# Gated output bias: added by VectorE between the bands in place of accumulating transfers, and the exponentials moved ahead of the first value copy

**Profile.** How to read it: one execution, slowest core, us unless ns; L and a number is a source line. 1 busy time by engine, 2 the same in 40 slices (tenths; PEclk the granted TensorE clock), 3 DMA queues, 4 the chain that set the end, 5 groups by cost and what they waited for, 6 DMA issues and landing times.

```text
span 493.8 us, 10541 instructions
## 1 busy us (share of the span) xinstructions
PE 468.7 (95%) x3706; PEld 364.3 (74%) x3706; DVE 269.2 (55%) x605; ACT 263.1 (53%) x519; POOL 158.2 (32%) x250
## 2 busy tenths in 40 slices
PE   8999969989899999999999999999999999999892
PEld 6675746666566666678988989898989989876561
DVE  4976849987569997655333332333333332315654
ACT  2655324456448798775455455546464455545430
POOL 2350400388401787541121120211121120007772
PEclk9999989999999999999999999999999999999997
DMA  8924892064113696450111111111121111013454
GB/s 291 318 77 143 205 247 76 1 191 145 50 44 84 179 293 172 152 161 23 44 54 35 54 55 54 35 54 54 44 56 33 55 54 44 13 44 96 139 150 127
DMA packets 32560, 51.23 MB, mean 104 GB/s; under 512 B 4604, under 2 KB 16924, under 8 KB 32512
## 3 DMA queue, kind: packets, MB, share of 16 engines
q1 hardware_dynamic: 24768, 36.59, 23.4%
q0 software_dynamic: 7184, 13.56, 11.1%
q10 hardware_dynamic: 560, 0.41, 0.3%
HBM read 37.79 MB, written 10.66 MB: 98 GB/s over the span
## 4 chain that ended last, share of the span: by engine, by line
PE 67%; DVE 17%; DMA 5%; POOL 3%; ACT 3%; issue 3%; SPq 0%; POOLq 0%; DVEq 0%; ACTq 0%
PE ps L862 20%; PE ps L845 19%; PE ps L761 10%; PE ps L781 10%; DVE hs L1325 3%; PE ps L796 2%; ACT hs L1021 2%; DVE xres L1296 2%; DVE stats L1120 2%; DVE xres L1467 2%; DMA wr<-crow_d 2%; PE ps L626 1%; PE ps L643 1%; POOL rt L537 1%; DVE wr L1199 1%
## 5 line engine op out<-in xcount | busy, mean ns | idle before, releaser
L1325 DVE SCALAR_TENSOR_TENSOR hs<-ps,hs 128x512 f16<-128x512 f32 (+1 forms) x156 | 99.9, 641 | 187.4 <-ACT hs L1021 187.3
L1018 ACT ACTIVATE ps<-ps 128x512 f32<-128x512 f32 (+1 forms) x156 | 85.2, 546 | 103.3 <-PE ps L761 56.5
L845 PE MATMUL ps<-rt,wr 128*128 128x256 f16 (+1 forms) x1104 | 117.3, 257 | 1.7 <-DVE rt L1493 1.3
L1021 ACT ACTIVATE hs<-ps 128x512 f16<-128x512 f32 (+1 forms) x156 | 87.1, 559 | 55.3 <-PE ps L862 49.4
L862 PE MATMUL ps<-wr,hs 128*128 x936 | 116.6, 273 | 0.0
L845 PEld LDWEIGHTS ps<-rt,wr 128*128 x1104 | 94.7, 98 | 14.0 <-issue 4.2
L862 PEld LDWEIGHTS ps<-wr,hs 128*128 128x128 f16 x936 | 90.3, 98 | 10.1
L529 POOL DMA_INDIRECT rt<-yn_d,gidx x39 | 37.6, 965 | 159.9 <-PE ps L796 152.8
L517 POOL DMA_INDIRECT tok_d<-tok,place x32 | 36.9, 1153 | 39.1 <-DVE place L1424 29.7
L761 PE MATMUL ps<-xt,wr 128*128 128x512 f16 x192 | 46.4, 379 | 2.1 <-DVE xt L1319 1.9
L781 PE MATMUL ps<-ws,hs 128*128 128x256 f16 x384 | 46.4, 273 | 1.7 <-DVE xres L1467 1.3
(11 more groups left out here) (227 smaller groups left out, 429.8 us busy)
## 6 DMA issues: line engine op xcount, KB each, us to landing
stage<-in_W SPq DMA_DIRECT2D x48, 256.0 KB, 3.6
wr<-in_W SPq DMA_DIRECT2D x32, 256.0 KB, 3.9
yslot_d<-stage SPq DMA_DIRECT2D x16, 256.0 KB, 2.1
xres<-in_x SPq DMA_DIRECT2D x4, 512.0 KB, 8.3
wr<-in_ctxT SPq DMA_DIRECT2D x4, 512.0 KB, 8.9
xres<-wr POOLq DMA_DIRECT2D x4, 512.0 KB, 12.1
yn_d<-wr POOLq DMA_DIRECT2D x4, 512.0 KB, 4.6
out_y<-xres SPq DMA_DIRECT2D x3, 512.0 KB, 3.5
```

What stands on the lines that cost most here:

```text
L845: last = mm(ps[:, n % RH, f * cols:(f + 1) * cols], wtile(w, a, k, (FU * g + f) * P, P), xst[:, j % RR, c, k, 0:cols], start=(m == 0), sto ...
L1018: act.activation(ps[:, n % RH, 0:cols], ps[:, n % RH, 0:cols], ACT.Gelu, scale=1.0 / (SC * SC)).then_inc(s.g_ready, 1)
L1021: act.activation(hs[:, n % RH, 0, 0:cols], ps[:, n % RH, 0:cols], ACT.Copy, scale=SC).then_inc(s.hi_done, 1)
L1325: v.scalar_tensor_tensor(out=hs[:, n % RH, 1, 0:cols], in0=ps[:, n % RH, 0:cols], scalar=SC, in1=hs[:, n % RH, 0, 0:cols], op0=ALU.mult, o ...
```

**Old kernel.**

- time, median of 3 runs: 494.96 us (494.83 to 498.47)
- the profiled execution: 495.58 us, span 493.8 us
- PE, DVE, ACT, POOL busy: 95%, 55%, 53%, 32%
- chain that ended last: PE 67%, DVE 17%, DMA 5%, POOL 3%, ACT 3%
- accumulating transfers `xres<-wr`, L499: 4, 512 KB each, 12.1 us to landing (median)
- VectorE operation of 128x512, L1325: 641 ns mean
- mean traffic: 104 GB/s, queue q0 (software_dynamic) 13.56 MB

**Task.**

```python
def xattn(queries, keys, values, ...):       # n_heads = 8, L = 512
    q = (queries @ Wq.T + bq); k = (keys @ Wk.T + bk); v = (values @ Wv.T + bv)
    corr = irfft(rfft(q) * conj(rfft(k)))    # over the rows
    mean_value = corr.mean(axis=(1, 2))
    _, index = top_k(mean_value.mean(axis=0), 6)
    weights = softmax(mean_value[:, index])
    agg = sum(take(v, (pos + index[i]) % L) * weights[:, i] for i in range(6))
    return agg @ Wo.T + bo
x = x + tanh(g_xattn) * xattn(layernorm(x), ctx, ctx, ...)
x = x + tanh(g_ffn) * ffn(layernorm(x))      # ffn: x + shared experts + routed experts
```

**Modification.**

- `valuebias` moves from behind the last sum of the bands to a place between the third pair of z products and the first band product, into another bank.
- The gate's tanh is taken at ScalarE's start. VectorE forms the gated bias behind the last row statistics, and adds it to `xres` in four operations of 128x1024 (`biased`), among the evacuations of the bands. The four transfers on GpSimd are gone.
- ScalarE does the exponentials before `uhalf(0)`, VectorE the diagonal before `uevac(0)`.
- Four warming products in place of six; four weight pieces are split one unit later.

```diff
@@ gpsimd
-            pool.wait_ge(s.gb_ready, 1)
-            for b in range(B):
-                tb = slice(b * TB, (b + 1) * TB)
-                pool.dma_start(xres[:, tb, :], bob.rearrange("p (a d) -> p a d", a=1).to_broadcast([P, TB, D]),
-                               accum_op=ALU.add).then_inc(res_in[b], 16)
@@ tensor
-            for i in range(6):
+            for i in range(4):
                 mm(ps[:, 3, 0:2 * P], warm[:, 0:P], warm[:, :], start=True, stop=True)
...
             def valuebias():
+                pe.wait_ge(s.w2_in, 16 * 2)
                 pe.wait_ge(s.bvb_ready, 1)
                 for o in range(KD):
-                    last = mm(ps[:, 7, 0:D], bvb[:, o, :], wo[:, o, :], start=(o == 0), stop=(o == KD - 1))
+                    last = mm(ps[:, 3, 0:D], bvb[:, o, :], wo[:, o, :], start=(o == 0), stop=(o == KD - 1))
                 last.then_inc(s.ubias_done, 1)
...  bandjob
-                if b < 2:
+                if b == 0:
                     pe.wait_ge(s.zbias_ready, 1)
+                elif b == 1:
+                    pe.wait_ge(s.gb_ready, 1)
...  ujob
-                    if q >= 2:
-                        pe.wait_ge(s.gb_ready, 1)
...
             zjobs(2)
+            valuebias()
             bandjob(0)
...
             gsumjob(B - 1).then_inc(s.gsum_done, 1)
-            valuebias()
@@ scalar
             act.copy(zbias, ps[:, 2, 0:2]).then_inc(s.zbias_ready, 1)
+            act.wait_ge(s.b_in, 16)
+            act.activation(gates[:, 2:4], graw, ACT.Tanh).then_inc(s.gate_done, 1)
...
             bandhalf(B - 1)
-            act.wait_ge(s.b_in, 16)
-            act.activation(gates[:, 2:4], graw, ACT.Tanh).then_inc(s.gate_done, 1)
...
-            uhalf(0)
             act.wait_ge(s.exp_req, 1)
             act.activation(crow[:, P - 1:SKEW - 1], cm, ACT.Exp, bias=sml[:, 1:2], scale=1.0 / D, accum_out=sml[:, 2:3]).then_inc(s.crow_ready, 1)
+            uhalf(0)
@@ vector
             norm(3)
+            v.wait_ge(s.ubias_done, 1)
+            v.wait_ge(s.small_in, 16)
+            link(v.tensor_tensor(bob, bob, ps[:, 3, 0:D], ALU.add))
+            v.wait_ge(s.gate_done, 1)
+            link(v.tensor_scalar(bob, bob, gates[:, 2:3], None, ALU.mult))
+            v.sem_inc(s.gb_ready, 1)
+
+            def biased(b):
+                if b:
+                    v.wait_ge(s.xn_ready, b * TB - TB // 2)
+                    v.wait_ge(s.xn_more, TB // 2)
+                tb = slice(b * TB, (b + 1) * TB)
+                v.tensor_tensor(xres[:, tb, :], xres[:, tb, :], bob.rearrange("p (a d) -> p a d", a=1).to_broadcast([P, TB, D]),
+                                ALU.add).then_inc(s.res_ready, 1)
+
             bandevac(0)
             for b in range(2, B):
                 zevac(2 * b)
                 zevac(2 * b + 1)
                 xntevac(2 * b)
                 xntevac(2 * b + 1)
+                biased(2 * b - 4)
+                if b == 2:
+                    biased(1)
                 bandevac(b - 1)
+            biased(3)
             bandevac(B - 1)
...
-            v.wait_ge(s.ubias_done, 1)
-            link(v.tensor_tensor(bob, bob, ps[:, 7, 0:D], ALU.add))
-            v.tensor_scalar(bob, bob, gates[:, 2:3], None, ALU.mult).then_inc(s.gb_ready, 1)
-            uevac(0)
             v.wait_ge(s.crow_ready, 2)
             v.tensor_scalar(diag, identf[0:B, 0:B], sml[:, 2:3], None, ALU.mult).then_inc(s.diag_ready, 1)
+            uevac(0)
...  mixed
-                v.wait_ge(res_in[b], 16)
+                v.wait_ge(s.res_ready, b + 1)
...
                 if m in (0, 1):
                     norm2(2 + m)
-                    for p in range(RING + SHORT + 2 * m, RING + SHORT + 2 * m + 2):
+                if m in (1, 2):
+                    for p in range(RING + SHORT + 2 * m - 2, RING + SHORT + 2 * m):
                         low(p)
```

More of the change, by code:

```diff
@@ L211, in build_kernel @@
                  "band_out0 band_out1 band_out2 band_out3 skew_in0 skew_in1 skew_in2 skew_in3 gsum_done chain crow_ready crow_out circ_ready mix_done x2_ready "
-                 "sb_ready circ_in0 circ_in1 circ_in2 circ_in3 gb_ready norm_req z_half xnt_half band_half u_half xnt_more exp_req diag_ready sums_done res_in0 res_in1 res_in2 res_in3 gate_done "
+                 "sb_ready circ_in0 circ_in1 circ_in2 circ_in3 gb_ready norm_req z_half xnt_half band_half u_half xnt_more exp_req diag_ready sums_done res_ready gate_done "
                  "rstd_req pool_chain newton_done norm_lead norm_first norm_ready yn_out0 yn_out1 xt_done xt_high xt_taken scaled base_done raw_done sig_req "
@@ L225, in build_kernel @@
         ctx_in = [s.ctx_in0, s.ctx_in1, s.ctx_in2, s.ctx_in3]
-        res_in = [s.res_in0, s.res_in1, s.res_in2, s.res_in3]
         circ_in = [s.circ_in0, s.circ_in1, s.circ_in2, s.circ_in3]
@@ L1234, in _ @@
             v.tensor_tensor(sbp[:, 0, :], sbp[:, 0, :], sbp[:, 1, :], ALU.add).then_inc(s.sb_ready, 1)
-            v.wait_ge(s.small_in, 16)
             v.tensor_scalar(cent[:, 0], centf, SC, None, ALU.mult).then_inc(s.cent_split, 1)
@@ L1244, in uevac @@
                 v.tensor_tensor(di, ps[:, 4 + 2 * (b % 2), :], di, ALU.subtract).then_inc(s.u_taken, 1)
-            v.wait_ge(s.gate_done, 1)
             v.tensor_scalar(gates[:, 0:1], gates[:, 3:4], 1.0 / (SC * SC), None, ALU.mult)
```

**Effect.** The kernel now needs 0.74% less time.

| | before | after |
|---|---|---|
| median of ten runs | 495.66 us (494.83 to 498.47) | 492.02 us (490.05 to 493.41) |
| the profiled execution, its span | 495.58 us, 493.8 us | 493.38 us, 491.6 us |
| first mixing product starts | 67.12 us | 62.92 us |
| value products behind the first mixing start | 72.33 us | 66.44 us |

The ratio is 0.9926, with a 95% interval of 0.990 to 0.9953: 3.6 us faster, where 5.8 us were forecast. The time lies within the range given, but the gain of 0.74% lies in the class within 1%, which had a chance of 0.33, and not in the likelier one of over 1%. The ten runs after are not spread evenly: two lie at 490.1 us, four between 491.6 and 492.0, four at 493.4.

The account below looks back on a forecast made before the run. The prediction took the attention head to be bound by a chain, the weights' way through DRAM to TensorE's mixing, not one engine's throughput. Gains 5.1 + 1.4 less 0.7 gave 5.8 us, so 489.2 us, 8 in 10 between 485.8 and 492.8 us.

Parts of the forecast that it names:

- The reading back would fall from 7.6 us towards 2.7 us without the accumulating transfers: Attention head: the skewed read of the exponentiated weights from DRAM shortens without the four transfers, up to 4.9 us gained.
- The exponentials first would give 1.3 us, the transfers' absence 4.9 us: Attention head: exponential starts at 54.02 instead of 55.35 us, and the reading back shortens; together 6.2 us before TensorE's bound.
- The first mixing product moves by 5.1 us, to 62.0 us, less the charge for the added work: Attention head, TensorE: mixing starts at about 62.0 instead of 67.12 us, bound by value products; 0.7 us charged for additions.
- The mixing's first half at full speed, 1.4 us: First half of the mixing on TensorE: no longer behind a 4.6 us pause, its products take about 1.4 us less.
- The added work costs 0.7 us: Band stage: bias product on TensorE, at most 1.06 us, and four VectorE additions, mostly in waits; 0.7 us charged in all.
- Everything behind hangs on this chain and moves with it: Behind the head: mixing, second norm and expert products move with the chain, carrying the full 5.8 us to the end.

**Why the prediction was right, and which step of it was not.**

**The main cause.** The kernel became 3.6 us faster because TensorE's wait of 4.6 us ahead of the first mixing product, for the softmax weights on their way through DRAM, shrank to 0.3 us. The four accumulating transfers no longer share the DMA engines with these weights: the first read of them landed in 3.2 us instead of 7.6 us, and the old kernel without the transfers had no wait there at all. The first mixing product starts at 62.92 instead of 67.12 us. And since TensorE does not stand still there, its clock does not fall: the first mixing takes 3.52 us instead of 5.21 us. Together 5.9 us are gained by 66 us. Of this the profiled execution gave 3.5 us back at two later pauses of 2.0 us, behind which the clock fell, and by the steps in their times eight of ten runs gave back 1.7 or 3.4 us. With these two pauses filled with products whose results nobody uses, the changed kernel took 490.28 us, four runs within 0.4 us of each other, against 496.32 us for the kernel before beside it.

**The reading back would fall from 7.6 us towards 2.7 us without the accumulating transfers: right.** It fell to 3.2 us. With only the transfers left out (and with them the output bias) the old kernel took 489.97 us.

**The exponentials first would give 1.3 us, the transfers' absence 4.9 us: wrong as a division.** With only the order changed (the exponentials ahead of the first value copy), and all four transfers kept, the old kernel took 491.28 us, and its first mixing product started 3.5 us earlier. Moving the exponential 0.7 us forward in time put the first of the row's two writes just ahead of the first of the transfers (issued 55.38 against 55.54 us) instead of 1.0 us behind it, and both the writing (2.37 to 1.23 us) and the first read (7.62 to 5.94 us) became shorter. I had taken the length of a contended transfer as fixed while moving its start. The end came out right all the same, because the next bound, the end of the value products at about 62.6 us, was in the sum. In the changed kernel, without the transfers, the order is worth little: behind the value copy the exponential started 4.1 us after the first value product in the old kernel and in the one without transfers, which would be 55.6 us here (estimate from these two traces), and it started at 55.41 us.

**The first mixing product moves by 5.1 us, to 62.0 us, less the charge for the added work: right in the sum, not in its parts.** With the charge of 0.7 us that is 4.4 us; it starts at 62.92 us, 4.2 us earlier. The value products ahead of it, though, did not start 1 us earlier for the missing bias product but 0.4 us later (51.49 against 51.12 us), as everything ahead of them comes later. And the forecast's own figures, 62.54 us less 1 us, give 61.5 us; the half microsecond up to 62.0 has no source in it. So it was partly luck that the head came out within 0.1 us of the forecast (5.9 us by 66 us).

**The mixing's first half at full speed, 1.4 us: right.** The first half took 1.97 us (62.92 to 64.89) instead of 3.46 us (67.12 to 70.58), 1.5 us less; the second half, of which nothing was forecast, gave another 0.2 us. The granted clock was 0.50 in the rows of the old kernel from 68 to 70 us and 1.00 in those of the new one. The Trainium skill, "TensorE: Matmul & The Clock Gate", section "What's actually happening", says that the array gets either half of the clock's pulses or all of them, by how busy it has been; the trace agrees, with 0.50 and 1.00 as the levels.

**The added work costs 0.7 us: 1.35 us by the two traces.** The sum over the last skewed band starts at 50.52 instead of 49.17 us. This point moves by itself: 49.51 to 49.84 us in three other kernels whose band stage is that of the old one, so 0.7 to 1.0 us is the safer figure. With the additions left out and the bias product kept it starts at 50.02 us, so the additions are about 0.5 us of this. The additions were short enough for VectorE's waits (1.21 us each), as estimated; what was not foreseen is that they hold up GpSimd. Its four row operations beside two of them took 4.21 us instead of 2.18 us, and 2.18 us again with the additions left out. The Trainium skill, "SBUF — State Buffer", section "Who interferes with whom", says that a VectorE instruction with two inputs in SBUF contends with a GpSimd instruction that reads SBUF; the trace agrees, and the 2.0 us lost are nearly the 2.35 us of the two additions. Only 0.5 us of it reached the last band.

**Everything behind hangs on this chain and moves with it: this is the step that failed.** It took the clock of the stages behind as unchanged. It holds up to 98 us, where the lead is 5.8 us. Behind the pause before the second row block it is 3.9 us, behind the pause at the routing's totals 2.3 us. Both pauses are 1.9 to 2.0 us in either kernel, but in the old one's trace the clock stayed at 1.00 behind them, and in the new one's it fell to 0.50: six products of 128x512 behind the first took 2.60 us instead of 1.47 us. The ten runs of the changed kernel lie at 490.1, 491.6 to 492.0 and 493.4 us, steps of about 1.7 us, the loss that the trace shows for one fall; that each step is one fall is read from the sizes, only the profiled executions show it. By that reading the median run has one, which is the 1.7 us between the 5.3 us gained without falls (span of 488.5 us with the pauses filled, against 493.8 us) and the 3.6 us measured.

**Left open.** Why the clock falls behind a pause of 2.0 us in some executions and not in others. At the routing's totals the pause was 2.0 us in the old kernel, in the one without transfers and in the one with only the exponentials moved, at full clock each time; it was 2.0 us in the changed kernel, in the one without additions and in the one with the weight pieces split early, at half clock. The pause before the second row block was 2.04 and 2.00 us, with half clock behind it, in the changed kernel and in the one without additions, and 1.87 to 1.91 us, with full clock, in the four that split the weight pieces early. Each of these is one execution. Putting the pieces' split back gave two runs at 489.7 us and two at 491.8 us, which does not settle whether that part of the change has a share in it. No run has the changed kernel with six warming products or with the value copy ahead of the exponentials again.

**What to carry to other kernels.**

- When a small transfer on the path shares the DMA engines with large ones off it, ask which is issued first: a start 0.7 us earlier, which put the first small write 0.16 us ahead of the large transfers and not 1.0 us behind, was worth 3.5 us at the first mixing product, where removing them was worth 4.1 us. Two fixes of one wait are not added up; each is worth the distance to the next bound.
- Price a pause of TensorE at its length plus what the clock costs behind it (1.7 to 2.2 us behind 4.6 us), and look at the other pauses, here of 2 us, before a gain in one place is passed on to the end. Filling these two with idle products cost the old kernel nothing in the median (496.25 against 496.32 us) and took the changed one from 492.02 to 490.28 us, though these two did not run beside each other (ratios to the old kernel 0.9926 and 0.9876).
- An addition that fits into VectorE's own idle time still has to be checked against GpSimd's work beside it: here 2.0 us on GpSimd, of which 0.5 us reached the last band.

**What the runs showed of the hardware.**

- In the changed kernel the granted clock fell to 0.50 behind TensorE's pauses of 2.04 and 1.99 us, 0.2 and 0.4 us behind the first product (at 101.95 and 132.67 us), and it stayed at 1.00 behind a pause of 1.99 us in three other kernels. With the weight pieces split early it fell 1.2 us behind the first product (131.92 against 130.70 us); in the old kernel with filled pauses it fell inside the pause of 4.61 us. With the two pauses cut to 0.3 us it stayed at 1.00 in the profiled execution, and the four times had no steps.
- Two writes of 8 and 2 KB, issued 0.16 us ahead of and 0.20 us behind the first of four accumulating transfers of 512 KB, had landed 1.23 us behind the second issue; issued 1.0 and 1.4 us behind it they took 2.37 us. A read of 256 KB issued 1.45 us behind the first took 5.94 us, one 3.77 us behind it 7.62 us, and without them the first reads took 3.1 to 3.2 us.
- GpSimd's operation of 128x256 with one input took 1.06 us in the mean of four beside two of VectorE's additions with two SBUF inputs, 0.56 us without them.
